# Two mixtures of experts around an attention: splitting the first mixture's weights before its tiles, and rows with buffers of their own

## What was changed

The first mixture loads all sixteen weight chunks straight into the place of their low halves, up to eight at a time, and splits all of them ahead of its tiles: ScalarE makes every high half; the low halves 0 to 4 and 11 to 15 are made by the vector engine, 5 to 10 by TensorE and ScalarE through PSUM. Its tiles carry no splits and no gates, and only four are written out. Row groups get three buffers of their own in the first mixture, and in the second eight that lie where the weights of experts 4 to 7 come later. The vector engine makes the token-by-slot columns itself, one operation for each choice, and the tables of the tiles (weight offsets, gates, masks) move behind the one-hot columns. The stores of the kept weights come every four tiles from the fourth instead of every three from the sixteenth. In the second mixture the weight loads from expert 2 on go out one at a time, 26 tiles are gated and 28 written out.

```diff
-SPLIT_FIRST = 4
-GATED = 14
-WRITTEN_OUT = 16
+IN_FLIGHT = 8
+IN_EXP, IN_RANKS, BY_TENSOR = 1, 5, 11
+GATED = 26
+WRITTEN_OUT = 28
...
+            self.xf_room = [low, sb("xf_in_w2_lo", [P, E * WE // 2], F32)]
...
-        self.staged = [sb(f"staged{i}", [P, 1024], F32) for i in range(STAGED)]
...
+            self.xf_ring = [sb(f"xf{i}", [P, WE], F32) for i in range(STAGED)]
...
-        self.xf = [*(mem.staged if from_kept else ()), *mem.shared]
+        self.xf = [w[:, g * WE:(g + 1) * WE] for w in mem.xf_room for g in range(GROUPS // 2)] if from_kept else \
+            [x[:] for x in mem.xf_ring]
...
             for e in range(self.HELD_BACK):
-                self.load_expert(sp, e)
-            for g in range(GROUPS):
-                sp.wait_ge(self.xf_stored[g % len(self.xf)], 16 * (g // len(self.xf) + 1))
+                for p in range(4):
+                    self.load_part(sp, e, p)
+            sp.wait_ge(self.kept_in, 64 * self.HELD_BACK)
+            sp.sem_inc(self.expert_in, self.HELD_BACK)
+            self.wait_rows(sp)
             store_sums()
-            for e in range(self.HELD_BACK, E + 2):
-                sp.wait_ge(self.kept_in[e % 2], 64 * (e // 2))
+            for e in range(self.HELD_BACK, E):
+                for p in range(4):
+                    self.load_part(sp, e, p)
+                    sp.wait_ge(self.kept_in, 64 * e + 16 * (p + 1))
                 sp.sem_inc(self.expert_in, 1)
-                if e < E:
-                    self.load_expert(sp, e)
         else:
             sp.wait_ge(c.x_rows[c.QUARTERS - 1], 16)
-            for n in range(STAGED):
+            for n in range(2 * E):
+                if n >= IN_FLIGHT:
+                    self.wait_raw(sp, n - IN_FLIGHT)
                 self.load_chunk(sp, n)
-            for n in range(STAGED, SPLIT_FIRST + STAGED):
-                sp.wait_ge(self.lo_in_psum, n - STAGED + 1)
-                self.load_chunk(sp, n)
+            self.wait_rows(sp)
             store_sums()
-            for n in range(SPLIT_FIRST + STAGED, 2 * E):
-                sp.wait_ge(self.lo_done, n - STAGED - SPLIT_FIRST + 2)
-                self.load_chunk(sp, n)
             self.keep_weights(sp)
...
-    def load_expert(self, sp, e):
+    def wait_rows(self, eng):
+
+        for i in range(len(self.xf_stored)):
+            eng.wait_ge(self.xf_stored[i], 16 * len(range(i, GROUPS, len(self.xf_stored))))
+
+    def wait_raw(self, eng, n):
+        eng.wait_ge(self.raw_in[n % IN_FLIGHT], 16 * (n // IN_FLIGHT + 1))
+
+    def load_part(self, sp, e, p):
 
         cut = slice(e * WE, (e + 1) * WE)
-        for p in range(4):
-            sp.dma_start(self.parts[p][:, cut].bitcast(F32), self.kept[p][:, cut]).then_inc(self.kept_in[e % 2], 16)
+        sp.dma_start(self.parts[p][:, cut].bitcast(F32), self.kept[p][:, cut]).then_inc(self.kept_in, 16)
...
-        src = self.c.ins[("w1", "w2")[n % 2]]
-        eng.dma_start(self.m.staged[n % STAGED][:], src[:, n // 2 * WE:(n // 2 + 1) * WE])\
-           .then_inc(self.staged_in[n % STAGED], 16)
+        src, (w, cut) = self.c.ins[("w1", "w2")[n % 2]], self.there(n)
+        eng.dma_start(w[1][:, cut].bitcast(F32), src[:, cut]).then_inc(self.raw_in[n % IN_FLIGHT], 16)
...
-        sp.wait_ge(self.lo_done, 2 * E - SPLIT_FIRST + 1)
+        self.wait_split(sp)
         for n in range(self.KEPT):
             p, e = n % 4, n // 4
             cut = slice(2 * e * WE, 2 * (e + 1) * WE)
-            sp.wait_ge(self.y_done, 3 * n + WRITTEN_OUT)
+            sp.wait_ge(self.y_done, 4 * n + 4)
             sp.dma_start(self.kept[p][:, cut], self.parts[p][:, cut].bitcast(F32)).then_inc(self.kept_out, 16)
 
+    def wait_split(self, eng):
+        eng.wait_ge(self.lo_done, 2 * E - (BY_TENSOR - IN_RANKS))
+        eng.wait_ge(self.lo_left, BY_TENSOR - IN_RANKS)
...
+        self.wait_raw(act, n)
+        act.activation(w[0][:, cut], w[1][:, cut].bitcast(F32), ACT.Copy).then_inc(self.hi_done, 1)
...
+        dve.tensor_tensor(w[1][:, cut], w[1][:, cut].bitcast(F32), w[0][:, cut].bitcast(F32), ALU.subtract)\
...
-            i, n = g % len(self.xf), g // len(self.xf)
+            x, stored = self.xf[g % len(self.xf)], self.xf_stored[g % len(self.xf_stored)]
+            if g >= len(self.xf):
+                act.wait_ge(stored, 16 * (g // len(self.xf)))
             act.wait_ge(self.shift_ready, g * GT * c.QUARTERS // NT + 1)
-            if i >= len(self.xf) - HOT:
-                act.wait_ge(self.scored, GROUPS)
-            if n:
-                act.wait_ge(self.xf_stored[i], 16 * n)
...
+            for n in range(3):
+                self.high_part(act, n)
+            weigh()
+            for n in range(3, IN_RANKS + 2):
+                self.high_part(act, n)
+            groups = iter(range(GROUPS))
+            for n in range(IN_RANKS + 2, BY_TENSOR):
+                normalise(next(groups))
+                low_part(n - 2)
+                self.high_part(act, n)
+            for n in range(BY_TENSOR - 2, BY_TENSOR):
+                normalise(next(groups))
                 low_part(n)
-            for g in range(SPLIT_FIRST + 2, GROUPS):
+            for g in groups:
                 normalise(g)
+            for n in range(BY_TENSOR, 2 * E):
+                self.high_part(act, n)
         act.wait_ge(self.comb_ready, 1)
         act.dma_start(rows[:, :, C:XW], m.logits[:]).then_inc(self.comb_stored, 16)
-        for t in range(NT):
-            g, at = t // HOT_T, slice(t % HOT_T * TOPK, (t % HOT_T + 1) * TOPK)
-            if t % HOT_T == 0:
-                act.wait_ge(self.at_slot_ready, g + 1)
-                if g >= HOT:
-                    act.wait_ge(self.hot_used, HOT_T * (g - HOT + 1))
-            act.activation(m.vals[g % HOT][:, at, :], m.at_slot[g % HOT][:, at, :], ACT.Copy,
-                           scale=self.c.token[:, t:t + 1]).then_inc(self.vals_ready, 1)
...
+                pool.wait_ge(self.tables_ready, 1)
...
+            for n in range(IN_EXP):
+                self.low_part(dve, n)
...
+            for n in range(IN_EXP, IN_RANKS):
+                self.low_part(dve, n)
...
-        ne = [P, NS, E]
-        do(dve.tensor_tensor(m.past[:], c.slot_iota[:, 0:NS].unsqueeze(2).to_broadcast(ne),
-                             m.endt[:].unsqueeze(1).to_broadcast(ne), ALU.is_ge))
-        do(dve.tensor_reduce(m.wsel[:], m.past[:], AX.X, ALU.add))
-        do(dve.tensor_tensor(m.same[:, 0:NS - 1], m.wsel[:, 0:NS - 1], m.wsel[:, 1:NS], ALU.is_equal))
-        do(dve.scalar_tensor_tensor(out=m.same[:, 0:NS - 1], in0=m.wsel[:, 1:NS], scalar=float(E),
-                                    in1=m.same[:, 0:NS - 1], op0=ALU.is_equal, op1=ALU.max))
-        dve.wait_ge(self.landed_counted, 2)
-        do(dve.scalar_tensor_tensor(out=m.landed[:, 0:NS - 1], in0=m.same[:, 0:NS - 1], scalar=-16.0,
-                                    in1=m.landed[:, 0:NS - 1], op0=ALU.mult, op1=ALU.add))
-        do(dve.tensor_scalar(m.woff[:], m.wsel[:], float(E - 1), float(WE), ALU.min, ALU.mult))
-        do(dve.tensor_scalar(m.wsel[:], m.wsel[:], float(E - 1), float(-E), ALU.min, ALU.add))
-        if self.from_kept:
-            do(dve.tensor_scalar(m.need[:], m.wsel[:, 0:GATED], float(E + 1), None, ALU.add))
-        else:
-            do(dve.tensor_scalar(m.spare_need[:], m.wsel[:, 0:GATED], 2.0, float(2 * E + 3 - SPLIT_FIRST), ALU.mult, ALU.add))
-            do(dve.tensor_scalar(m.need[:], m.spare_need[:], 1.0, None, ALU.max))
-            dve.sem_inc(self.lo_done, 1)
-        do(dve.tensor_tensor(m.expert_of[:], c.e_iota[:].unsqueeze(1).to_broadcast(ne),
-                             m.wsel[:].unsqueeze(2).to_broadcast(ne), ALU.is_equal))
-
-
         n = HOT_T * TOPK
-        for g in range(GROUPS):
-            if g % len(self.xf) >= len(self.xf) - HOT:
-                dve.wait_ge(self.xf_stored[g % len(self.xf)], 16 * (g // len(self.xf) + 1))
         for g in range(NT // HOT_T):
             if g >= HOT:
                 dve.wait_ge(self.hot_used, HOT_T * (g - HOT + 1))
             at = slice(n * g, n * (g + 1))
-            dve.tensor_tensor(m.at_slot[g % HOT], c.slot_iota[:, 0:NS].unsqueeze(1).to_broadcast([P, n, NS]),
-                              m.slot[:, at].unsqueeze(2).to_broadcast([P, n, NS]), ALU.is_equal)\
-               .then_inc(self.at_slot_ready, 1)
             dve.tensor_tensor(m.hot[g % HOT], c.slot_iota[:].unsqueeze(1).to_broadcast([P, n, P]),
                               m.lane[:, at].unsqueeze(2).to_broadcast([P, n, P]), ALU.is_equal)\
                .then_inc(self.hot_ready, 1)
+            for i in range(n):
+                t = HOT_T * g + i // TOPK
+                last = dve.tensor_scalar(m.vals[g % HOT][:, i, :], c.slot_iota[:, 0:NS], m.slot[:, n * g + i:n * g + i + 1],
+                                         c.token[:, t:t + 1], ALU.is_equal, ALU.mult)
+            last.then_inc(self.vals_ready, 1)
+        ne = [P, NS, E]
```

(134 more changed lines are left out.)

1 line of the change is left out of this document (removed).

## The program it belongs to

```python
# x: 8 x 512 tokens of 256 features; E = 8 experts, top 2, F = 512; 16 heads
def ffn(x):
    rn = layernorm(x) * ln_gamma + ln_beta
    probs = softmax(rn @ gate_w.T)
    rw, sel = top_k(probs, 2)
    comb = sum(one_hot(sel, E) * rw[..., None], axis=1)
    h = gelu(einsum('nc,efc->enf', x, w1))
    y = einsum('enf,ecf->enc', h, w2)
    return einsum('enc,ne->nc', y, comb)
x = x + 0.5 * ffn(layernorm(x))
x = x + attention(layernorm(x))
x = x + 0.5 * ffn(layernorm(x))
```

## Where the time went without the edit

| | us |
|---|---|
| median of 3 runs (1431.02 to 1437.48) | 1432.05 |
| the profiled execution, its own time | 1432.46 |
| its span in the trace | 1430.7 |
| first mixture: indices ready | 81.3 |
| first mixture: first hidden product (L79) starts | 87.03 |
| first mixture: start of turning h (L848), two tiles eleven apart | 96.60 and 142.06 |
| second mixture: last row group computed (L460) ends | 1128.8 |
| second mixture: indices ready | 1148.7 |
| second mixture: first gather (L527) starts | 1149.60 |
| second mixture: first hidden product starts | 1157.40 |
| second mixture: first hidden product of tile 6 starts | 1183.01 |

### Profiler output for the unedited kernel

The page is one execution under the profiler, slowest core; times in us unless marked ns, Lnnn a source line. Parts: engine busy times, 40 slices in busy tenths (PEclk is TensorE's granted clock), DMA queues, the critical chain, the costliest instruction groups (busy, mean ns, idle before and its releaser), DMA issues.

```text
span 1430.7 us, 30154 instructions
## 1 busy us (share of the span) xinstructions
PE 1226.0 (86%) x8722; PEld 995.0 (70%) x8723; DVE 884.6 (62%) x2273; ACT 740.7 (52%) x1892; POOL 682.5 (48%) x590
## 2 busy tenths in 40 slices
PE   5269999999469999999999999999978169999997
PEld 4147888888346777767676776767756157888887
DVE  6556444444438787777877777787775834444443
ACT  5554333333247666666666666666663633333332
POOL 4037666666124443434434343343443026777775
PEclk9679999999779999999999999999999579999999
DMA  6836566665471606143160614416003794444444
GB/s 211 264 89 143 134 155 158 167 173 101 124 170 55 139 6 162 26 107 84 44 147 0 158 32 95 96 39 137 1 1 134 223 392 80 74 75 73 73 74 60
DMA packets 99982, 160.01 MB, mean 112 GB/s; under 512 B 17808, under 2 KB 61584, under 8 KB 97872
## 3 DMA queue, kind: packets, MB, share of 16 engines
q1 hardware_dynamic: 55456, 112.24, 27.6%
q0 software_dynamic: 27264, 37.82, 16.0%
q10 hardware_dynamic: 17200, 9.18, 2.2%
HBM read 80.55 MB, written 78.66 MB: 111 GB/s over the span
## 4 chain that ended last, share of the span: by engine, by line
PE 62%; DVE 12%; ACT 9%; issue 8%; DMA 6%; SPq 1%; POOL 1%; ACTq 0%; POOLq 0%; DVEq 0%
PE psum L79 15%; PE psum L80 12%; PE psum L81 12%; PE psum L1502 7%; ACT p_rows L1306 6%; DVE negmax L1397 5%; PE psum L848 4%; PE psum L1514 4%; PE psum L1441 3%; DMA w_lo<-kept_w_lo 2%; PE psum L842 2%; PE psum L1449 2%; DVE p_rows L1330 1%; ACT xt_xf_hot L460 1%; DMA moe_xf<-xt_xf_hot 1%
## 5 line engine op out<-in xcount | busy, mean ns | idle before, releaser
L1330 POOL TENSOR_SCALAR p_rows<-p_rows,factor 128x128 f32<-128x128 f32 (+3 forms) x256 | 273.4, 1086 | 414.9 <-DVE factor L1406 414.9
L1306 ACT ACTIVATE p_rows<-psum,negmax 128x512 f32<-128x512 f32 (+3 forms) x512 | 263.3, 533 | 126.7 <-DVE negmax L1397 126.6
L872 ACT ACTIVATE h<-psum 128x512 f32<-128x512 f32 x142 | 84.8, 597 | 327.0 <-PE psum L81 327.0
L1397 DVE TENSOR_REDUCE negmax<-psum 128x1 f32<-128x512 f32 (+3 forms) x512 | 209.4, 482 | 51.1 <-PE psum L1449 51.1
L900 DVE TENSOR_TENSOR xt_lo<-psum,xt_hi 128x256 fp32r<-128x256 f32 x142 | 60.3, 425 | 252.0 <-ACT xt_hi L876 250.3
L527 POOL DMA_INDIRECT xg<-moe_xf,ids x142 | 141.8, 998 | 151.7 <-DVE ids L705 94.7
L1502 PE MATMUL psum<-ident,p_rows 128*128 128x128 f32 x1280 | 167.7, 280 | 26.3 <-ACT p_rows L1306 23.2
L1502 PEld LDWEIGHTS psum<-ident,p_rows 128*128 128x128 f32 x1280 | 149.0, 144 | 43.1 <-ACT p_rows L1306 22.7
L79 PE MATMUL psum<-w_hi,ht_lo 128*128 x568 | 171.9, 303 | 0.2
L80 PE MATMUL psum<-w_lo,ht_hi 128*128 x568 | 160.5, 283 | 0.0
L81 PE MATMUL psum<-w_hi,ht_hi 128*128 x568 | 160.2, 282 | 0.0
(11 more groups left out here) (187 smaller groups left out, 2610.9 us busy)
## 6 DMA issues: line engine op xcount, KB each, us to landing
q_rows<-q_rows_d SPq DMA_DIRECT2D x64, 192.0 KB, 5.0
k_rows<-k_rows_d SPq DMA_DIRECT2D x64, 192.0 KB, 5.6
q_rows_d<-xn_or_qk SPq DMA_DIRECT2D x45, 256.0 KB
staged<-in_w SPq DMA_DIRECT2D x16, 512.0 KB, 3.8
kept_w_hi<-w_hi SPq DMA_DIRECT2D x8, 1024.0 KB, 4.8
kept_w_lo<-w_lo SPq DMA_DIRECT2D x8, 1024.0 KB, 4.7
w_hi<-kept_w_hi SPq DMA_DIRECT2D x16, 512.0 KB, 8.4
w_lo<-kept_w_lo SPq DMA_DIRECT2D x16, 512.0 KB, 8.9
```

The lines of the kernel that those rows point to most:

```text
L872: act.activation(m.h[p][:], hb[p][:], ACT.Gelu).then_inc(self.gelu_done, 1)
L1306: last = act.activation(m.rows_of(h)[:, IN_ROWS[i]:IN_ROWS[i] + (i + 1) * P], s[:, AT_QUERY[i]:AT_QUERY[i] + (i + 1) * P], ACT.Exp, bias=m ...
L1330: last = eng.tensor_scalar(m.rows_of(h)[:, cut], m.rows_of(h)[:, cut], m.factor[h % 2][:, i:i + 1], None, ALU.mult)
L1397: dve.tensor_reduce(m.negmax[:, i, h % GH:h % GH + 1], s[:, AT_QUERY[i]:AT_QUERY[i] + (i + 1) * P], AX.X, ALU.max, negate=True).then_inc(s ...
```

## Forecast, written ahead of the run

The prediction had only the start and early tiles of each mixture move, with nothing changed in between. Its terms +3 -7 +6 -3 summed to -1 us, giving 1431 us, range 1420 to 1442.

## Timing with the edit

Change in run time: +0.82%.

| | us | ratio to the kernel before |
|---|---|---|
| before, six runs | 1434.53 (1430.38 to 1437.48) | |
| changed, six runs | 1445.09 (1443.83 to 1448.95) | 1.0082, 95% interval 1.0061 to 1.0103 |
| changed, measured once more, four runs | 1446.46 (1444.68 to 1446.86) | 1.0079, 1.0062 to 1.0096 |

The two medians lie 10.6 us apart; the ratio's interval reaches from 8.8 to 14.8 us. The profiled execution of the changed kernel took 1447.3 us, its span is 1445.5.

The account below looks back on a forecast made before the run.

Parts of the forecast that it names:

- The wait for the stored rows goes, and the start of the first mixture is 3 us later: First mixture's start: the 15.70 us wait goes, other work comes; first hidden product near 90 us instead of 87, +3 us.
- the price of a token column: Token columns on the vector engine: eight small operations a group at 0.13 us, an estimated 8 us.
- Ten low halves on the vector engine: First mixture's start: ten at 1.22 us each, one hidden in the exponentials' wait, 11 us before the first tile operation.
- The first mixture's tiles lose fourteen gates: -7 us: First mixture, tiles 0 to 13: a gate costs 0.5 us a tile, splits next to nothing; removing the gates saves 7 us.
- the stores only spread: First mixture's tiles: the sixteen stores of kept weights only spread, with no term in the sum.
- Twelve more gates in the second mixture: +6 us: Second mixture's tiles: gates grow from 14 to 26, twelve tiles at 0.5 us each, +6 us.
- The indices of the second mixture stay where they were: Second mixture's start: tables (3.8 us) move behind the columns, token columns take about their place, so no shift.
- Single loads give back 3 us at the first gather and the first six tiles: Second mixture: with one load in flight, the first gather (6 us before) and next tiles (4.3 us apart) give back 3 us.
- The strongest way to slower: Second mixture: single loads take 5.5 us each, tile 26 waits for all experts some 15 us, kernel 1446 us.

## Review

### Why the prediction was wrong

I forecast 1431 us and no change that matters; the kernel took 1445.09, ratio 1.0082 (1.0061 to 1.0103), outside the range of 1420 to 1442. The main cause is work put in front of both mixtures' first tile on the vector engine, the token columns above all: with the second mixture's token columns alone put back to one operation a group, the kernel took 1439.13 us against 1446.46 for the changed kernel beside it, 7.3 us less. Next come twelve more register gates, which cost 5.1 us in their stretch; with all register gates of the second mixture replaced by constants the kernel took 1438.27 us, a ratio to the kernel before of 1.0047 instead of 1.0082, about 5 us less. The gain that was to pay for the gates was lost to moved stores.

- **The wait for the stored rows goes, and the start of the first mixture is 3 us later: direction right, term too small.** The 15.70 us wait went, and the accumulation on TensorE began at 64.5 us, as worked out (64). The first product came at 92.77 us (94.16 in a second trace) instead of 87.03: +5.7 to +7.1 us. The step that failed is the price of a token column, 0.13 us each as estimated; no run shows that figure. Eight of them and one lane operation take 2.81 us a group and not 2.2, so eight take 1.67 us, 0.21 us each. Over the six groups that follow the accumulation's start this is 3.7 us more than counted. The Trainium skill, VectorE: DVE Perf Modes, section on the TRN2 errata of SBUF-source operations, says that a fixed extra latency is paid by each instruction, so that many small tiles pay it again and again. The trace agrees: the same 568 columns in one operation take 0.66 us from its start to the next operation's, in eight operations 1.67 us. The eight also scale by the token number, so the trace does not show the fixed part by itself.
- **Ten low halves on the vector engine.** Their cost was read right from a row of 1.22 us. With the last five left out, the first product came 6.07 us after the indices instead of 8.89: they cost 2.8 us of their 5.77, since the first gather runs under the rest.
- **The first mixture's tiles lose fourteen gates: -7 us, and the stores only spread. This is the step that failed most.** From first y to last it took 265.11 us, before 264.73: nothing gained. With the stores put back to every third tile from the sixteenth, it took 259.79: tiles without gates and splits do save 4.9 us, less than the 7 forecast. The stores do not only spread: three put among the first twelve tiles cost 2.8 us there, and at every fourth tile instead of every third the stretch of tiles 12 to 66 took 207.39 us (206.68 in a second trace) instead of 204.51, though it holds 13 stores instead of 16. I had taken the number of stores for their cost. Which of gates, splits and raw loads the 4.9 us belong to was not tried.
- **Twelve more gates in the second mixture: +6 us. About right.** Tiles 12 to 23 took 44.60 us instead of 39.51, +5.1. With constants in place of register values they took 38.98. What a gate costs is seen in two places of the chain: a gap ahead of the tile, mostly 0.14 to 0.41 us, and a first product of 0.50 us instead of 0.23.
- **The indices of the second mixture stay where they were. Wrong by the same mis-sized term.** The eight groups took 1.00 us more each, 8.1 us, against 3.8 us of tables moved behind them, of which 1.6 us still stand ahead of the indices, partly under TensorE's last group; from lane numbers to indices it took 24.51 us instead of 19.62. This is +4.9 us that I had set at zero.
- **Single loads give back 3 us at the first gather and the first six tiles.** Right in the first part: from indices to the first tile's low half 5.21 us instead of 8.30. With four loads at a time put back it was 8.39. No gain in the first six tiles is shown: they took 24.03 and 24.88 us instead of 25.47, but 24.65 with four loads at a time put back, and up to 25.64 in other runs with single loads.
- **The strongest way to slower, a stall at tile 26 behind single loads of 5.5 us, did not happen.** A load landed in 3.9 to 4.0 us and the last went out at 1245.43 us, 17 tiles into the mixture and not 26. The kernel was slower for other reasons.

With what the runs showed, the sum by the second trace is +8.3 (first y of the first mixture), -0.1 (its tiles), 0.0 (attention and start of the second), +6.2 (second mixture's tiles) = 14.4 us between the last y of two traces. The 0.0 is made of +4.9 from lane numbers to indices, -3.1 from there to the first product, -1.3 from the first product to the first y, and -0.5 in the attention. The -1.3 goes with the clock of TensorE: its granted share rose from 0.50 to 1.00 some 8 us after the first product before and 4 us after it here. The medians differ by 10.6 us, and 14.4 lies within the ratio's interval.

### What to carry to other kernels

When work moves from an idle engine to the one that sets the next stage, count instructions and not elements: eight operations of 71 elements took 1.67 us where one of 568 took 0.66, sixteen groups long. A background transfer is priced by where it falls, so that moving it is a change of its own; and a gate read from a register cost about 0.5 us a tile here on a busy TensorE, so gate by constants where the data allow it, or gate few tiles.

### What the runs showed that was not expected

- Stores of 1 MB of kept weights at every third tile, in step with the loop of six, cost less than stores at every fourth. Tiles 12 to 66 took 204.51 us with it in both the kernel before and the changed kernel with these stores put back, and 206.4 to 207.6 us with every fourth, in six traces. Why the step matters was not tried.
- The clock of TensorE rises in one tile's time or in two. In the first trace of the changed kernel the 4 us behind the first tile's first products had a granted clock of 1.00 (2.4 GHz); in the second it stayed at 0.50 (1.2 GHz). The products in it took 0.63 us instead of 0.39, and the tile came 1.3 us later. Windows of the first trace and, in the second fence, of the second: us, busy us (instructions) of each engine, PEclk, DMA share, GB/s.

```profile
92.70:97.00 4.30, 3.35 (x8) 2.27 (x8) 0.36 (x2) 0.87 (x2) 1.55 (x2) 0.56 0.12 31
97.00:101.00 4.00, 2.95 (x15) 2.32 (x16) 1.28 (x7) 1.36 (x3) 1.28 (x2) 1.00 0.14 37
```

```profile
94.10:98.50 4.40, 3.35 (x8) 2.27 (x8) 0.47 (x3) 0.87 (x2) 1.66 (x2) 0.50 0.11 31
98.50:102.50 4.00, 3.91 (x12) 3.12 (x12) 0.08 (x3) 0.87 (x2) 0.52 (x2) 0.50 0.13 34
```

- The attention, the same instructions in all kernels, took between 806.5 and 810.7 us together with the start of the second mixture, in all traces but the one with that mixture's columns put back (799.77), where the indices came 8.1 us sooner. Differences of up to 4 us between two traces are therefore read within a stretch and not from their ends.
